# Moving one finish and one pair of small roundings earlier in the step of a two-layer adapter kernel

### Which function is being tuned?

```python
# layer 0 (adapters on a common W; 4 experts, top 2 of a softmax), folded into few products by the kernel
x = x + _L0_ffn_ref(_L0_cond_ref(x, itok_B_0_23, W, b, lora_As, lora_Bs), A, B, Wr)
# layer 1
w = weight[adapter_ids]                                  # one 512x512 weight per batch
y = jnp.einsum('bsi,boi->bso', x, w)
result = jnp.einsum('bnd,od->bno', y, W_base) + b_base
logits = jnp.einsum('bnd,ed->bne', y, W_gate)            # 8 experts
top_p, top_i = jax.lax.top_k(softmax(logits), 2)
route_w = ...                                            # the two, normalized, zero elsewhere
h = jnp.einsum('bnd,erd->bner', y, A)
hw = h * route_w[..., None]
x = x + result + jnp.einsum('bner,eor->bno', hw, B) * SCALING
```

### Which lines change?

In ScalarE's list the rounding of batch 1's transposed activations, `hwT_hi(1)`, stands ahead of the first half of batch 4's weight in step 2. In VectorE's list `hwT_lo(1)` likewise stands ahead of `cond_lo(4, 0)` in step 2, and in step 1 `finish(0)` stands ahead of `route1(1)` and `x_lo(3)`, where it stood behind both. All other steps are as they were, and no instruction is added or left out.

```diff
             for b in range(1, NB - 2):          # ScalarE
                 if b + 2 in ROUND:
                     x_hi(b + 2)
+                if b == 2:
+                    hwT_hi(b - 1)
+                if b + 2 in ROUND:
                     cond_hi(b + 2, 0)
-                hwT_hi(b - 1)
+                if b != 2:
+                    hwT_hi(b - 1)
                 yT_hi_copy(b)
...
             for b in range(1, NB - 2):          # VectorE
+                if b == 2:
+                    hwT_lo(b - 1)
                 if b > 1 and b + 2 in ROUND:
                     cond_lo(b + 2, 0)
-                hwT_lo(b - 1)
+                if b != 2:
+                    hwT_lo(b - 1)
                 yT_low(b)
...
                 if b + 2 in ROUND:
                     cond_lo(b + 2, 1)
                     if b == 1:
+                        finish(b - 1)
                         route1(b)
                     x_lo(b + 2)
-                finish(b - 1)
                 if b > 1:
+                    finish(b - 1)
                     route1(b)
```

### What does the profiler show before the change?

One profiled execution on the slowest core, in us unless ns is written; L12 is line 12 of the kernel. 1 busy time (PEld: TensorE's weight loads), 2 busy tenths in 40 slices (PEclk: granted clock), 3 DMA queues, 4 the chain that ended last, 5 costly groups with the idle time before them and its releaser, 6 DMA issues.

```text
span 95.0 us, 1702 instructions
## 1 busy us (share of the span) xinstructions
PE 89.1 (94%) x570; PEld 80.1 (84%) x570; DVE 64.0 (67%) x176; ACT 41.4 (44%) x83; POOL 6.4 (7%) x14
## 2 busy tenths in 40 slices
PE   5999999999999999999579999999999999999970
PEld 5998999957866958998479889989988998999960
DVE  0014039699996999979396989678678774358460
ACT  0063235888399738010950780574178013231200
POOL 7400000000007800000000000000000000000000
PEclk9999999999999999999999999999999999999999
DMA  2999999999993989789813910200020020020006
GB/s 42 360 337 320 392 382 417 422 412 417 411 426 119 266 257 386 228 343 336 321 59 103 400 55 0 87 23 0 0 110 7 0 110 0 0 110 3 0 9 212
DMA packets 5854, 18.72 MB, mean 197 GB/s; under 512 B 660, under 2 KB 1940, under 8 KB 4822
## 3 DMA queue, kind: packets, MB, share of 16 engines
q1 hardware_dynamic: 4260, 16.46, 47.1%
q10 hardware_dynamic: 1586, 2.16, 6.3%
HBM read 16.26 MB, written 2.10 MB: 193 GB/s over the span
## 4 chain that ended last, share of the span: by engine, by line
PE 80%; DMA 6%; DVE 5%; SPq 2%; issue 2%; ACT 1%; ACTq 0%; DVEq 0%
PE bank L744 8%; PE bank L894 8%; PE bank L896 8%; PE bank L895 7%; DMA xT<-xT_dram 6%; PE bank L838 5%; PE bank L831 5%; PE bank L901 5%; PE bank L818 4%; PE bank L888 3%; PE bank L841 2%; PE bank L834 2%; PE bank L793 2%; PE bank L873 2%; PE bank L794 2%; PE bank L875 2%
## 5 line engine op out<-in xcount | busy, mean ns | idle before, releaser
L590 DVE TENSOR_TENSOR cond1l<-cond1f,cond1h 128x1024 fp32r<-128x1024 f32 x12 | 14.5, 1223 | 3.3 <-ACT cond1h L349 3.3
L894 PE MATMUL bank<-mix1h,yTh 128*128 128x256 f32 (+1 forms) x52 | 16.2, 312 | 0.0
L896 PE MATMUL bank<-mix1h,yTl 128*128 128x256 f32 (+1 forms) x52 | 16.1, 309 | 0.0
L895 PE MATMUL bank<-mix1l,yTh 128*128 128x256 f32 (+1 forms) x52 | 16.0, 308 | 0.0
L349 ACT CAST cond1h<-cond1f 128x1024 fp32r<-128x1024 f32 x12 | 12.6, 1049 | 0.0
L400 ACT ACTIVATE ex<-lg,top 128x8 f32<-128x8 f32 x8 | 2.4, 303 | 19.4 <-DVE top L526 19.4
L895 PEld LDWEIGHTS bank<-mix1l,yTh 128*128 128x128 f32 x52 | 9.8, 189 | 0.0
L894 PEld LDWEIGHTS bank<-mix1h,yTh 128*128 128x128 f32 x52 | 9.8, 189 | 0.0
L896 PEld LDWEIGHTS bank<-mix1h,yTl 128*128 128x128 f32 x52 | 9.8, 188 | 0.0
L744 PE MATMUL bank<-left,xT 128*128 128x84 f32 x64 | 8.0, 276 | 0.2 <-DMA xT<-xT_dram 0.2
L744 PEld LDWEIGHTS bank<-left,xT 128*128 128x128 f32 x64 | 7.5, 191 | 0.5 <-DMA xT<-xT_dram 0.3
(11 more groups left out here) (109 smaller groups left out, 185.8 us busy)
## 6 DMA issues: line engine op xcount, KB each, us to landing
cond1f<-cond_dram SPq DMA_DIRECT2D x8, 1024.0 KB, 7.2
xT<-xT_dram SPq DMA_DIRECT2D x4, 512.0 KB, 5.9
xn<-xn_dram SPq DMA_DIRECT2D x4, 512.0 KB, 7.6
out_dram<-out_sb ACTq DMA_DIRECT2D x7, 256.0 KB, 2.0
mix1f<-mix_dram SPq DMA_DIRECT2D x1, 784.0 KB, 9.8
head<-head_dram SPq DMA_DIRECT2D x1, 512.0 KB, 4.2
mix1f<-mix_dram SPq DMA_DIRECT2D x1, 512.0 KB, 10.6
head<-head_dram SPq DMA_DIRECT2D x1, 392.0 KB, 3.4
```

The source lines that it names most:

```text
L590: TT(cond1l[p][:, ks], cond1f[b % 3][:, ks], cond1h[p][:, ks].bitcast(fp32), ALU.subtract).then_inc(cond1_lo, 1)
L894: mm(ps, yTh[b % 2][:, k], h[:, k], start=k == 0, stop=False, skip_group_check=True)
L895: mm(ps, yTh[b % 2][:, k], l[:, k], start=False, stop=False, skip_group_check=True)
L896: return mm(ps, yTl[b % 2][:, k], h[:, k], start=False, stop=k == K - 1, skip_group_check=True)
```

### How fast was the old version?

| | before |
|---|---|
| median of 3 runs | 97.2 us (97.18 to 97.37) |
| profiled execution: its time / its span | 96.77 us / 95.0 us |
| PE (matmul) busy | 89.1 us, 94% of the span |
| VectorE (DVE) busy | 64.0 us, 67% |
| ScalarE (ACT) busy | 41.4 us, 44% |
| granted TensorE clock | 1.0 of full speed |
| share of PE in the chain that ended last | 80% |
| mean of one low part of half a weight, `cond1l`, L590 on DVE | 1223 ns |
| mean of one high part of half a weight, `cond1h`, L349 on ACT | 1049 ns |
| mean of the low part of y, `yTl`, L646 on DVE | 691 ns |
| mean of the high part of y, `yTh`, L391 on ACT | 588 ns |
| PE's idle time before L873 (`low_rank`), released by `hw1Tl` L629 | 1.7 us, one wait |

### Faster or slower?

The kernel now needs 1.7% less time.

The changed kernel takes 95.55 us in the median of 4 runs (95.39 to 95.73), against 97.2 us (97.18 to 97.37, also 4 runs now). The ratio is 0.9827, with a 95% interval of 0.9804 to 0.985, so it is faster by 1.5 to 2.0%. In the profiled executions the span went from 95.0 to 93.6 us. Lines have moved a little: the low-rank products of L873 to L875 are L881 to L883 after the change, the transpose of L852 is L860, the first common-weight product of L894 is L902, and the casts keep their numbers.

The account below looks back on a forecast made before the run. The prediction took TensorE to bound the kernel: 48.16 less 46.34, with about 0.1 of a slower first product, is 1.9 us, and 97.2 less 1.9 is 95.3 us, with a range of 95.0 to 96.2.

Parts of the forecast that it names:

- TensorE's one wait of size: Step 2, before the first low-rank product: it starts at 48.16 us but could at 46.34, so the wait would go.
- all later steps would move up: Steps after step 2: they show no wait of TensorE's, so 97.2 less 1.9 gives 95.3 us.
- The finish fits before the route: VectorE, before the route at 41.32 us: idle 0.41 takes most of about 0.67; route some 0.2 later, no new wait.
- The times along the path: Step 2: store near 42.4 us, hw1Th near 44.25, hw1Tl near 44.9, yTl near 47.3, needed near 47.5, margin 0.2.
- The sum: Low-rank products in step 2: 48.16 less 46.34, with about 0.1 of a slower first product, is 1.9 us.
- The other side: VectorE's finish: xn landing only just before 43.8 delays route, transpose slips over 2 us, about 97.6; unlikely, slower 0.03.

### Why was the prediction right?

The forecast was 95.3 us, within 95.0 to 96.2; 95.55 us was measured. It held that TensorE's one wait of size, in step 2 (from its first product with batch 3's weight to its first with batch 4's), would go, and that all later steps would move up.

**The main cause.** A store that waited on ScalarE held up that engine's whole next step, and TensorE paid for it. ScalarE's list had the store of batch 0 ahead of the casts for batch 4's product, the store waited for VectorE's finish (the adding of x to batch 0's output), and the finish stood behind the route (the choice of batch 1's experts). The casts started at 45.07 us after 3.00 us of idling, and TensorE waited 1.67 us for the low part of the transposed activations. With the whole change, which puts the finish ahead of the route, the casts waited 0.19 us, TensorE's wait was gone, and the step fell from 10.47 to 8.54 us. The finish moved alone gave 8.52 us, the same gain. The store moved alone on ScalarE, with VectorE's order as it was, gave 8.86, so 1.61 of the 1.93 us came back by taking the store's wait out of the casts' way. The order of the small roundings (the high and low part of batch 1's transposed activations) moved alone gave 9.83 us: ScalarE still idled 2.99 us, and TensorE waited 1.03 us for the low part of y instead.

The Trainium skill, page "Trainium Architecture — The Big Picture", section "Inside one NeuronCore", states that each engine has its own instruction stream and that engines synchronize only through semaphores. The traces agree: the cast of x, which needs nothing of the finish, was released by it in the kernel before ("3.00 <-DVE out_sb L641"), because of the wait that stood ahead of it in the list.

**The finish fits before the route.** The forecast had VectorE's idle 0.41 us ahead of the route take most of the finish's 0.67, and the route start 0.2 us later without a new wait. Set back by the 0.57 us that the profiled execution after the change came later into step 2 than that of before, the route's copy started at 41.50 instead of 41.32, 0.18 later, and the transpose behind it followed without a wait.

**The times along the path.** Set back in the same way, the high part of the activations was cast at 44.24 (forecast 44.25), its low part was ready at 44.88 (44.9), the low part of y at 47.31 (47.3), and TensorE asked for it at 47.54 (47.5). The store went at 41.97, 0.4 earlier than forecast: I had put it behind the exponential, but it was issued 0.03 us after the exponential had started, so ScalarE's issuing ran beside it. That changed nothing, since the cast behind it then waited for the transpose.

**The sum.** The forecast was a gain of 1.9 us: the low-rank products start at 46.34 instead of 48.16, and the first of them is no longer slower by 0.1. Step 2 went from 10.47 to 8.54 us, by 1.93, and the rest of the span, 41.98 before and 41.94 after, moved up whole, as forecast.

**What was not in it.** The medians differ by 1.65 us, not 1.93. The forecast laid the whole gain on the median and had no term for what happens ahead of the step. The profiled execution after the change waited 1.26 us on ScalarE for batch 0's weight, until 18.76 us, and entered step 2 at 43.12 us instead of 42.55; the first instruction that was moved runs at 41.40. Six profiles (the kernel before, the changed kernel twice, and three kernels with a part of the change or with the store moved) entered the step between 42.53 and 43.63 us, the changed kernel alone at 43.12 and 43.52. A second set of runs gave 97.57 us before and 95.67 with the change, a difference of 1.90. By the spans of the timed launches of that set, the kernel before entered the step at an estimated 42.85 to 43.35 us and the changed kernel at 42.82 to 43.52, so no cost of the change shows there. The shortfall of the first set has the size of what the start varies by; its cause in those very launches is not shown. How near to 95.3 the median fell was therefore luck in part; the step's 1.93 was not.

**The other side.** The strongest way to a slower kernel was that xn, the x that the finish adds, comes late and holds up the route behind it. It did not occur: the finish started at 41.40 us, right behind the weight's low part. The trace of the kernel before could have settled this ahead of the run: there the load of xn was issued at 15.9 us and landed 13.4 us later, some 12 us before the finish needs it.

**What the second half of the change does.** Beside the moved finish, the new order of the small roundings brings no time here: 8.54 us with it, 8.52 without. The forecast did not say which half would carry the gain. The times do not credit the second half either: 95.05 us with the finish moved alone and 95.67 with both in the same set, with runs that overlap (94.92 to 95.82 and 95.2 to 96.01). It shifts the slack. With the finish alone the operand of the low-rank products was ready 0.33 us ahead of TensorE's use and the low part of y 0.92; with both, 1.46 (46.91 less 45.45) and 0.23.

### What carries over to other kernels?

A store issued from an engine that also computes puts its wait into that engine's list. Look for idle time there that ends in the producer of the stored tile, and move the producer into a gap, or the store behind the work that does not need it: here the first gave 1.95 us of the step and the second 1.61. And when one edit holds two reorderings, run each alone, since the second may only move slack from one operand to the next.

### What did the runs show of the hardware?

The first loads do not arrive alike from profile to profile, though the lists of the queue that issues them were the same. The load of batch 0's weight (1 MB) took 5.7 us from issue to landing in the kernel before and 5.6 with the finish moved alone; with the whole change it took 6.8 and 6.7 us in two profiles, with the store moved alone 6.7, with the small roundings moved alone 7.2. The cast that needs it, on ScalarE, in the kernel before and with the change (timelines of ACT, one fence each):

```profile
17.62 1.05 ACT L362 CAST cond1h<-cond1f 128x1024 fp32r<-128x1024 f32 x1
```

```profile
18.76 1.04 ACT L362 CAST cond1h<-cond1f 128x1024 fp32r<-128x1024 f32 x1 [1.26 <-DMA cond1f<-cond_dram]
```

In three of six profiles ScalarE waited for this load, by 0.85 to 1.26 us. In the second profile of the changed kernel the load was as late, but ScalarE came to the cast only at 18.73 us. There the delay arose before: TensorE's first 32 products with the head took longer (timelines of PE, the first profile with the change and the second):

```profile
4.65 3.78 PE L739 MATMUL bank<-head 128*128 128x128 f32 x32
```

```profile
4.65 5.07 PE L739 MATMUL bank<-head 128*128 128x128 f32 x32
```

TensorE's first product with x followed at 9.08 us in the first and at 10.24 in the second. The granted clock was 1.0 of full speed in this stretch of both; what slowed the products is not shown. Such differences ahead of step 2 came to 1.10 us between the six profiles (42.53 to 43.63). The length of step 2, read between two products of TensorE, is free of them and repeated within 0.02 us for the changed kernel (8.54 and 8.52).
